# Recurrence phase of a fused LSTM/MoE kernel: residual split and token mix moved from GpSimd to VectorE and ScalarE

### What does this kernel compute?

```python
xW = jnp.einsum('ntd,dk->ntk', x, Wx) + b
def step(carry, xw_t):
    prev_h, prev_c = carry
    a = xw_t + prev_h @ Wh
    i, f, o = (jax.nn.sigmoid(a[:, j*H:(j+1)*H]) for j in range(3))
    g = jnp.tanh(a[:, 3*H:])
    next_c = f * prev_c + i * g
    next_h = o * jnp.tanh(next_c)
    return ((next_h, next_c), next_h)
...
xprev = jnp.concatenate([shift_state[:, None, :], x[:, :-1]], axis=1)
xk = x + (xprev - x) * time_maa_k      # token mix, scattered to expert rows
```

### Which lines change?

GpSimd loses `split_low`, `mix_shift` and `mix_add`. VectorE makes the low part at steps 13 and 14. The mix is written as `maa * previous + (1 - maa) * current`: ScalarE weighs the previous tokens (4 operations of 128x128 at steps 4 and 9), VectorE adds the weighted current ones (4 operations of 128x128 at steps 5 and 10). The turning of rows goes from step 5 to step 6, and the convolution's second half is dealt out anew over steps 8 to 15.

```diff
-    CONV_AT = [[0, 5, 10, 15, 18, 21, 24, 28, 32], [0, 4, 9, 14, 18, 21, 24, 29, 32]]
+    CONV_AT = [[0, 5, 10, 15, 18, 21, 24, 28, 32], [0, 5, 10, 13, 17, 20, 23, 27, 32]]
-    SCALE_AT, TURN_AT, ROWS_AT = (4, 10), (5, 13), (6, 14)
+    SCALE_AT, MIX_AT, TURN_AT, ROWS_AT = (4, 9), (5, 10), (6, 13), (7, 14)
+    LOW_AT = (13, 14)
...
-            def split_low(m, four, q):
-                pool.wait_ge(s["x1_hi_ready"], 2 * m + q + 1)
-                if later(m, 2):
-                    pool.wait_ge(s["xw_summed"], NBLK * (m - 1))
-                g.tensor_tensor(x1_lo[four % 2][:, two(q), :], stream[four][:, two(q), B:],
-                                x1_hi[four % 2][:, two(q), :].bitcast(F32), ALU.subtract).then_inc(s["x1_split"], 1)
-            def mix_shift(m, four, u):
...
-                g.tensor_tensor(mix, stream[four][:, :, u * P:u * P + P], stream[four][:, :, B + u * P:B + u * P + P],
-                                ALU.subtract).then_inc(s["shift_ready"], 1)
-            def mix_add(m, four, u):
-                pool.wait_ge(s["scaled_ready"], KD * (2 * m + u + 1))
-                g.tensor_tensor(mix, mix, stream[four][:, :, B + u * P:B + u * P + P], ALU.add).then_inc(s["mixed"], 1)
...
-            def scale_shift(m, u):
-                act.wait_ge(s["shift_ready"], 2 * m + u + 1)
+            def weigh_last(m, four, u):
+                r = 2 * m + u
+                if later(m, 1) or u:
+                    act.wait_ge(s["rows_turned"], r)
+                act.wait_ge(s["halo_ready"], m + 1)
+                act.wait_ge(s["x2_done"], r + 1)
                 for k in range(KD):
-                    a(mix[:, k, :], mix[:, k, :], ACT.Identity, scale=maa_k[:, k:k + 1])\
-                        .then_inc(s["scaled_ready"], 1)
+                    a(mix[:, k, :], stream[four][:, k, u * P:u * P + P], ACT.Copy, scale=maa_k[:, k:k + 1])\
+                        .then_inc(s["weighed"], 1)
...
+            def split_low(m, four, q):
+                dve.wait_ge(s["x1_hi_ready"], 2 * m + q + 1)
+                v.tensor_tensor(x1_lo[four % 2][:, two(q), :], stream[four][:, two(q), B:],
+                                x1_hi[four % 2][:, two(q), :].bitcast(F32), ALU.subtract).then_inc(s["x1_split"], 1)
+            def mix_in(m, four, u):
+                dve.wait_ge(s["share_ready"], 1)
+                for k in range(KD):
+                    dve.wait_ge(s["weighed"], KD * (2 * m + u) + k + 1)
+                    v.scalar_tensor_tensor(out=mix[:, k, :], in0=stream[four][:, k, B + u * P:B + u * P + P],
+                                           scalar=maa_now[:, k:k + 1], in1=mix[:, k, :], op0=ALU.mult,
+                                           op1=ALU.add).then_inc(s["mixed"], 1)
...
+                    if ahead >= 2 and st in LOW_AT:
+                        split_low(n + 2, (four + 2) % 4, LOW_AT.index(st))
+                    if later(n, 1) and st in MIX_AT:
+                        mix_in(n - 1, (four - 1) % 4, MIX_AT.index(st))
```

More of the change, by code:

```diff
@@ L126, in recur_phase @@
     wo = carve(D)[0:N_STATE + 1]
-    bias, conv_b, maa_k = carve(NBLK), carve(KD), carve(KD)
+    bias, conv_b, maa_k, maa_now = carve(NBLK), carve(KD), carve(KD), carve(KD)
     bp_b, bp_c, bs, a_log, dt_log = [carve(1)[0:N_STATE] for _ in range(5)]
@@ L162, in recur_phase @@
              "carry_added", "state_ready", "y_ready", "out_done", "x1_ready", "x1_hi_ready", "x1_split",
-             "xw_summed", "xw_ready", "x2_done", "halo_ready", "shift_ready", "scaled_ready", "mixed",
+             "xw_summed", "xw_ready", "x2_done", "halo_ready", "share_ready", "weighed", "mixed",
              "rows_turned", "rows_ready", "index_ready", "scattered", "pool_passed", "sp_passed", "center_landed"]
@@ L324, in scatter @@
                                      oob_is_err=False).then_inc(s["scattered"], 16)
-            for q in range(2):
-                split_low(0, 0, q)
             pool.wait_ge(s["zeros_made"], 1)
@@ L333, in _ @@
             pool.dma_start(y_d[E * CAP:E * CAP + 1, :], zeros[0:1, 0:D]).then_inc(s["zero_stored"], 16)
-            for q in range(2):
-                split_low(1, 1, q)
             g.tensor_copy(stream[0][:, :, 0:B], cond).then_inc(s["halo_ready"], 1)
@@ L343, in tile @@
                         .then_inc(s["halo_ready"], 1)
-                    before_it = (four - 1) % 4
-                    mix_shift(n - 1, before_it, 0)
-                    mix_add(n - 1, before_it, 0)
                     if isinstance(n, int) and n == 1:
@@ L349, in tile @@
                         pool.wait_ge(s["slots_landed"], 16 * STEPS)
[L350 to L357, removed]
+                    for u in range(2):
+                        scatter(n - 1, u)
             tiles(pool, tile)
             for u in range(2):
-                mix_shift(NLT - 1, 3, u)
-                mix_add(NLT - 1, 3, u)
                 scatter(NLT - 1, u)
@@ L402, in turn_rows @@
                     pe.wait_ge(s["rows_ready"], r)
-                pe.wait_ge(s["mixed"], r + 1)
+                pe.wait_ge(s["mixed"], KD * (r + 1))
                 for k in range(KD):
@@ L582, in tile @@
                     if later(n, 1) and st in SCALE_AT:
-                        scale_shift(n - 1, SCALE_AT.index(st))
+                        weigh_last(n - 1, (four - 1) % 4, SCALE_AT.index(st))
                     if later(n, 1) and st in ROWS_AT:
@@ L588, in _ @@
             for u in range(2):
-                scale_shift(NLT - 1, u)
+                weigh_last(NLT - 1, 3, u)
                 keep_rows(NLT - 1, u)
@@ L657, in add_block @@
                     dve.wait_ge(s["x2_stored"][four % 2], 16 * (pair - 1))
-                    dve.wait_ge(s["mixed"], 2 * (m - 3))
+                    dve.wait_ge(s["mixed"], 2 * KD * (m - 3))
                     dve.wait_ge(s["halo_ready"], m - 2)
@@ L738, in _ @@
                 convolve(0, q, 0, CONVS // 2)
+            v.tensor_scalar(maa_now, maa_k, -1.0, 1.0, ALU.mult, ALU.add).then_inc(s["share_ready"], 1)
             dve.wait_ge(s["small_ready"], 4)
@@ L758, in _ @@
                     add_block(m, 0, m, q)
+                for q in range(2):
+                    split_low(m, m, q)
                 for q in range(2):
@@ L791, in _ @@
             tiles(dve, tile)
+            for u in range(2):
+                mix_in(NLT - 1, 3, u)
 def split_products(nc, out, left, right, first, last):
```

### Where does the old version spend its time?

How to read it: one execution, slowest core, us unless ns; L and a number is a source line. 1 busy time by engine, 2 the same in 40 slices (tenths; PEclk the granted TensorE clock), 3 DMA queues, 4 the chain that set the end, 5 groups by cost and what they waited for, 6 DMA issues and landing times. The chain is left out here.

```text
span 4274.8 us, 115998 instructions
## 1 busy us (share of the span) xinstructions
PE 3840.3 (90%) x45058; PEld 2624.1 (61%) x45058; DVE 3104.3 (73%) x9883; ACT 1775.6 (42%) x5459; POOL 618.9 (14%) x657
## 2 busy tenths in 40 slices
PE   3799999999999999999999999999599999989900
PEld 3466666666656666665666666665378878869900
DVE  8777787777777777787777787755454455439989
ACT  2233433333433333433333433333244444338866
POOL 4011110110110110110110111110100000005634
PEclk8899999999999999999999999999899999999955
DMA  5211001111001111010011010000234333415412
GB/s 209 88 31 36 26 29 31 31 32 33 26 29 31 30 31 35 26 33 27 28 32 36 26 33 26 26 19 12 104 118 158 137 118 128 154 59 163 155 71 86
DMA packets 143014, 267.65 MB, mean 63 GB/s; under 512 B 19589, under 2 KB 85637, under 8 KB 139458
## 3 DMA queue, kind: packets, MB, share of 16 engines
q1 hardware_dynamic: 120896, 185.19, 12.9%
q0 software_dynamic: 17696, 66.79, 4.3%
q10 hardware_dynamic: 3938, 8.96, 0.6%
HBM read 177.33 MB, written 83.92 MB: 61 GB/s over the span
## 5 line engine op out<-in xcount | busy, mean ns | idle before, releaser
L424 PE MATMUL bank<-buf,buf 128*16 128x256 f32 x32768 | 1873.3, 380 | 68.5 <-DVE buf L695 56.8
L424 PEld LDWEIGHTS bank<-buf,buf 128*16 128x16 f32 x32768 | 906.3, 97 | 904.7 <-DVE buf L695 101.9
L797 PE MATMUL bank<-buf,buf 128*128 128x256 f32 (+1 forms) x3584 | 1181.7, 330 | 25.2 <-DVE buf L1182 22.4
L798 PE MATMUL bank<-buf,buf 128*128 128x256 f32 (+1 forms) x3584 | 1121.3, 313 | 0.0
L799 PE MATMUL bank<-buf,buf 128*128 128x256 f32 (+1 forms) x3584 | 1120.6, 313 | 0.0
L611 DVE SCALAR_TENSOR_TENSOR buf<-buf,buf,buf 128x256 f32<-128x256 f32 x1920 | 880.4, 485 | 0.8 <-issue 0.8
L673 DVE STREAM_TRANSPOSE buf<-bank 128x256 f32<-128x256 f32 x1024 | 458.7, 448 | 544.5 <-PE bank L424 510.6
L797 PEld LDWEIGHTS bank<-buf,buf 128*128 128x128 f32 x3584 | 677.1, 189 | 275.9 <-issue 237.6
L570 ACT ACTIVATE buf<-buf 128x96 f32<-128x96 f32 x1024 | 290.6, 284 | 1208.4 <-DVE buf L678 1208.0
L799 PEld LDWEIGHTS bank<-buf,buf 128*128 128x128 f32 x3584 | 678.7, 189 | 41.2
L798 PEld LDWEIGHTS bank<-buf,buf 128*128 128x128 f32 x3584 | 679.9, 190 | 38.5
(11 more groups left out here) (132 smaller groups left out, 3035.8 us busy)
## 6 DMA issues: line engine op xcount, KB each, us to landing
buf<-in_wk SPq DMA_DIRECT2D x16, 2048.0 KB, 9.7
buf<-in_wv SPq DMA_DIRECT2D x16, 2048.0 KB, 9.8
buf<-in_xT SPq DMA_DIRECT2D x62, 496.0 KB, 3.9
buf<-x_scratch SPq DMA_DIRECT2D x31, 544.0 KB, 4.3
buf<-in_xT SPq DMA_DIRECT2D x32, 512.0 KB, 3.7
expert_in_scratch<-buf POOLq DMA_DIRECT2D x16, 1024.0 KB, 22.2
x_scratch<-buf SPq DMA_DIRECT2D x32, 512.0 KB, 5.0
buf<-expert_in_scratch SPq DMA_DIRECT2D x16, 1024.0 KB, 11.7
```

What stands on the lines that cost most here:

```text
L424: last = mm(gate_ps[hf][32 * j:32 * j + B, 0:HCOLS], hist[:, k, at_step(slot_at)], wh[:, k, j * GCOLS + hf * HCOLS:j * GCOLS + (hf + 1) * ...
L797: nc.tensor.matmul(out, left[0], right[0], start=first, stop=False)
L798: nc.tensor.matmul(out, left[0], right[1], start=False, stop=False)
```

### What were the times without the change?

| | |
|---|---|
| median of 3 runs (lowest to highest) | 4284.19 us (4283.78 to 4284.27) |
| the profiled execution: own time, span | 4276.5 us, 4274.8 us |
| stretch 1000 to 2500 us of the LSTM: TensorE matmul busy, granted clock | 1474.28 us, 1.00 |
| same: VectorE, ScalarE, GpSimd busy | 1177.10, 565.99, 166.50 us |
| same: weight loads of L424 waiting for VectorE's L695 | 36.8 us in 80 waits |
| one tile, first transpose of step 0 to the same of the next tile | 1510.90 to 1601.80 us |
| VectorE idle before the first transpose of step 6; of step 0 | 0.73; 0.67 us |
| step 0's L424 weight loads, start; next block's start | 1508.05; 1513.47 us |
| L678 at step 0, with L304 of GpSimd beside it | 0.59 us |
| L678 at step 5, with L309 of GpSimd beside it | 0.74 us |
| GpSimd L294, L304, L309: mean of one | 1.29, 1.28, 1.28 us (two of each a tile) |
| VectorE L660 (128x512 sum); L611 (128x256): mean of one | 0.68; 0.48 us |
| ScalarE L525 (128x128 scaling): mean of one | 0.39 us |

### Faster or slower?

The edit saved 0.57% of the run time.

The changed kernel takes 4259.96 us (median of 4 runs, 4258.25 to 4260.44) against 4284.23 us before (4 runs, 4283.78 to 4284.87): ratio 0.9943, 95% interval 0.9925 to 0.996, a gain of 24.3 us.

What follows compares the result with a forecast made beforehand. TensorE was taken to set the LSTM phase's pace unless VectorE is late; 0.83 us a tile saved, 26 us in all, with about 3 us added before the loop and about as much regained after, gave 4258 us (4241 to 4275).

Steps and rivals of the forecast that it cites:

- The main cause: LSTM phase: GpSimd's whole-tile operations delay VectorE's add of the input part, 1.83 us beside L304 against 0.28 to 0.29 undisturbed.
- step 0: LSTM step 0, with L304 again: it took 5.42 us, 0.2 us over.
- the hold nearly hidden: LSTM step 5: the delay by GpSimd there was called nearly hidden, with no separate size given.
- the loss at step 7: LSTM step 7: the late hidden state made it take 6.59 us where 6.07 would do, so 0.52 us.
- At step 8: LSTM step after the held one: it took 5.37 us where 5.20 would do, so 0.17 us.
- Its sum for a whole tile: Loop: about 0.9 us a tile saved, less about 0.05 us of new wait, leaving 0.83 us, 26 us in all.
- about as much back: After the loop: the shorter chain of mixes gives back about as much as the four splits add before it, about 3 us.
- about 3: Before the loop: VectorE is the busy engine and gains four splits, about 3 us.
- The four additions at step 5: VectorE at step 5: about 1 us, filling 0.73 us of idle time plus 0.45 us that L678 gets back.
- the row turning: Step 6, which now has the row turning: any small lateness from step 5 falls there; no size given.
- the two more pieces of convolution: Step 15: 0.8 us issued against 0.67 us idle, about 0.05 us of new wait.
- The prediction's case for a slower kernel: New VectorE operations 0.6 us late at steps 5 and 15: 37 us against 28 saved, about 4293 us; slower had chance 0.08.

### Why was the prediction right?

Predicted were 4258 us (4241 to 4275) for the removal of GpSimd's elementwise work from the recurrence; measured were 4259.96, against 4284.23 before. The mechanism was the one named, but several terms of the sum were off, and that the sum came within 2 us of the measured time is in part luck.

**The main cause is the one that was named.** GpSimd's difference of the token mix, 1.3 us on 128x512 elements, held VectorE's add of the input part, which is the head of each LSTM step's chain. With only GpSimd's two mix operations left out of the old kernel, and VectorE's work as it was, the kernel took 4249.87 us against 4285.02. With idle GpSimd operations of the same shape put into the new kernel it took 4325.27 against 4259.96. Where only these two operations were left out, a tile was shorter by 0.4 us at step 7 (6.62 to 6.21), 0.13 at step 8 (5.34 to 5.21) and 0.22 to 0.32 at step 0 (5.43 or 5.53, in two traces of the old kernel, to 5.21); step 5, where the prediction called the hold nearly hidden, stayed (5.65 to 5.64). The Trainium skill, "SBUF — State Buffer", section "Who interferes with whom", says that a VectorE instruction with two SBUF inputs contends with a GpSimd instruction that reads SBUF, and that one with at most one SBUF input, outside the 2-port modes, does not. The traces agree: with the new placement alone the add (two SBUF inputs) took 1.34 us beside the difference, and with the low part back on GpSimd the transpose out of PSUM kept its 0.45 us beside the subtraction.

**The reach of the cause was too wide.** The prediction took all of GpSimd's elementwise operations as one suspect, though its sum charged only the mix. In the old kernel's trace none of the 64 subtractions that make the low part overlapped an add. With them back on GpSimd the kernel took 4254.80 us, 5 us less than the full change. Of the 6.0 us between those two traces, 2.2 us lie ahead of the loop, where VectorE is the busy engine, 2.2 us at one turnaround of the loop (tile 12), which varies from one execution to another, and 2.1 us in the tiles of the loop; the end was 0.6 us longer.

**The floor of step 7 was mis-sized.** The floor is what a step takes when nothing holds it. The prediction measured the loss at step 7 against 6.07 us, the length of a step with other extra matmuls, and got 0.52. With the wait gone, step 7 takes 6.21 in every other kernel, so the term was 0.39. The right floor stood in the old kernel's trace: step 14 has the same four extra matmuls as step 7 (both have those of the first layer's inputs), and there TensorE waited for nothing but issue and took 1593.74 - 1587.54 = 6.20 us.

```profile
1587.54 3.15 PEld L424 LDWEIGHTS bank<-buf,buf 128*16 128x16 f32 x64 [0.17 <-issue]
...
1593.74 3.15 PEld L424 LDWEIGHTS bank<-buf,buf 128*16 128x16 f32 x64 [0.38 <-issue]
```

At step 8 the prediction had 0.17 us; the change gave 0.07 there, since 0.13 of hold went and the new placement took some back. Its sum for a whole tile, 0.83 us, measured 0.56 against the first trace of before and 0.7 against the second; over the loop it had forecast 26 us, and the traces show 21.2.

**What made up for it.** The last three tiles have no extra matmuls at step 7 to hide behind. There the hold was 1.14 us (6.35 to 5.21) in the first two of them and 0.95 in the last: together they fell from 256.6 to 253.1 us in the second trace of before against after. And from the last block of the recurrence to the end the time fell from 1236.8 to 1232.6, where the prediction had "about as much back" as three microseconds. That end goes with the new form of the mix after the loop: it took 1232.7 us as well with idle GpSimd operations put into the loop, and 1236.3 with the new placement alone. By stretches, second trace of before against after: until step 1 of tile 1, 234.2 to 237.2 (+3.0, as forecast "about 3", but +2.1 against the first trace); the loop, 2810.1 to 2788.9 (-21.2); the rest, 1236.8 to 1232.6 (-4.2); together -22.4 of the spans' 4281.2 - 4258.7 = 22.5. The pair of first traces shows only 16 us, since that trace of before was a short one (4276.5 us, when all other runs of it took 4281.9 to 4285.8). The medians differ by 24.3 us, 1.8 more than the spans of these two traces; that and the 1.2 us more after the loop are what brought the sum so close.

**The added work on VectorE fits, as forecast.** The four additions at step 5 took 1.12 us together (estimated: about 1), and the row turning's 0.44 us moved from step 5 to step 6 without any loss (5.65 + 5.19 before, 5.21 + 5.63 after). At step 15 the two more pieces of convolution were put at 0.05 us; with the old dealing of the convolution, step 0 was shorter by 0.09 and steps 15 and 8 longer by 0.07 together, and the kernel's time was the same (4254.43 against 4254.80, both with the low part on GpSimd).

**The side that did not come.** The prediction's case for a slower kernel was VectorE late by 0.6 us at two steps of each tile, from its own new work, 4293 us. It did not come. VectorE can be that late, but through GpSimd: the new step tables with GpSimd's arithmetic still in place took 4317.91 us.

### What carries over to other kernels?

An engine with little work can still set the pace, by holding another engine's operation at the head of the critical chain: look for a group whose mean is above its undisturbed duration, and for what runs beside its longest cases. What such a meeting costs depends on when the two start, so a new placement of innocent work can make it several times as costly; and an operation that never meets the critical one is free where it is. So move only the operations that collide, and read the length that a step cannot go below from a step with exactly the same matmuls.

### What was not expected of the hardware?

- A GpSimd operation can hold an add whose record starts before its own: at step 7 the add starts at 1549.87 and GpSimd's difference at 1550.24, and the add ends with it, 0.16 us behind, after 1.83 us instead of 0.29. The Trainium skill, "SBUF — State Buffer", section "SBUF: two separate sides", says that whichever starts first gets the shared ports for its whole instruction; by the records of this trace the later one had them. This is no single case: 30 adds of this trace start 0.12 to 0.56 us before the difference and are held until 0.16 us after its end, each while a scatter's DMA instruction runs on GpSimd just ahead of the difference (here until 1550.22). Elsewhere an operation that started first kept its time: with the new placement alone, three pieces of the convolution started 0.32 us before GpSimd's sum and took their 0.48 us. Spans on GpSimd are rough, so whether behind a scatter the order of issue is the other way is open.
- The scatter's DMA instruction itself does not hold VectorE: with GpSimd's difference and sum left out, 32 adds (two SBUF inputs) started while it ran and took 0.291 to 0.294 us, their usual time; 28 of them ended before it did.
- The loop's turnaround costs TensorE some 5 to 8 us at each of tiles 12 and 20 (step 0 there 10.80 to 13.23 us in the eight traces, against 5.19 to 6.37 in the other tiles from tile 1 on), and in the old kernel this varied by 1.5 and 1.9 us from one execution to another. That is about half of the 6.4 us by which the two traces of the old kernel differ.
